# Three sets of low weight parts: from two engines to DVE alone

**Trace summary.** The page is one execution under the profiler, slowest core; times in us unless marked ns, Lnnn a source line. Parts: engine busy times, 40 slices in busy tenths (PEclk is TensorE's granted clock), DMA queues, the critical chain, the costliest instruction groups (busy, mean ns, idle before and its releaser), DMA issues.

```text
span 162.3 us, 2860 instructions; the slowest of 8 cores (161.5 to 162.8 us)
## 1 busy us (share of the span) xinstructions
PE 150.4 (93%) x1060; PEld 129.0 (79%) x1060; DVE 103.8 (64%) x166; ACT 75.8 (47%) x195; POOL 78.0 (48%) x68
## 2 busy tenths in 40 slices
PE   0289899999999999999999999999999999999893
PEld 0135799989698967697779999989999997877872
DVE  0302729758854561479998356867576598999543
ACT  3101258966937433209101648627191897691010
POOL 4100014060606060097962051978565699799940
PEclk9999999999999999999999999999999999999999
DMA  6899999999999999999999999999999981000001
GB/s 127 232 298 316 335 334 315 336 344 323 335 306 315 314 308 279 186 288 375 291 308 351 338 325 332 326 343 343 272 291 340 323 310 54 4 0 2 0 0 65
DMA packets 12590, 41.72 MB, mean 257 GB/s; under 512 B 1616, under 2 KB 2000, under 8 KB 12368
## 3 DMA queue, kind: packets, MB, share of 16 engines
q1 hardware_dynamic: 12576, 41.54, 81.5%
HBM read 41.28 MB, written 0.26 MB: 256 GB/s over the span
## 4 chain that ended last, share of the span: by engine, by line
PE 68%; DVE 14%; POOL 6%; issue 4%; DMA 4%; ACT 2%; SPq 0%; DVEq 0%; ACTq 0%
PE bank L329 31%; DVE WL L236 6%; PE bank L318 6%; DMA ring<-in_wSQ 4%; POOL WL L236 4%; PE bank L289 4%; PE bank L455 3%; PE bank L481 3%; PE bank L308 3%; PE bank L561 2%; PE bank L301 2%; PE bank L304 2%; PE bank L494 2%; PE bank L497 2%; PE bank L500 2%
## 5 line engine op out<-in xcount | busy, mean ns | idle before, releaser
L236 POOL TENSOR_TENSOR WL<-ring,WH 128x512 fp32r<-128x512 f32 x32 | 48.2, 1529 | 46.0 <-ACT WH L577 46.0
L236 DVE TENSOR_TENSOR WL<-ring,WH 128x512 fp32r<-128x512 f32 x32 | 33.5, 1073 | 1.5 <-ACT WH L577 1.5
L577 ACT ACTIVATE WH<-ring 128x1024 fp32r<-128x1024 f32 x32 | 31.8, 1049 | 0.0
L329 PEld LDWEIGHTS bank<-cT,ring 128*128 128x128 f32 x256 | 29.3, 192 | 1.0 <-issue 0.8
L329 PE MATMUL bank<-cT,ring 128*128 128x128 f32 x256 | 30.1, 276 | 0.0
L329 PE MATMUL bank<-xT,ring 128*128 128x128 f32 x256 | 29.8, 275 | 0.0
L329 PEld LDWEIGHTS bank<-xT,ring 128*128 128x128 f32 x256 | 29.4, 192 | 0.6 <-DVE V L707 0.3
L974 POOL TENSOR_TENSOR cP<-cP,crec 128x512 f32<-128x512 f32 x8 | 8.7, 1087 | 17.0 <-DVE crec L862 16.9
L577 ACT ACTIVATE KT<-bank 128x512 f32<-128x512 f32 x8 | 4.8, 599 | 20.3 <-PE bank L329 20.1
L605 ACT ACTIVATE sP<-sP,smax 128x128 f32<-128x128 f32 x32 | 12.4, 392 | 2.7 <-DVE smax L719 2.6
L652 ACT ACTIVATE cP<-cP,cmax 128x128 f32<-128x128 f32 x32 | 12.5, 392 | 2.6 <-DVE cmax L854 2.6
(11 more groups left out here) (117 smaller groups left out, 223.5 us busy)
## 6 DMA issues: line engine op xcount, KB each, us to landing
ring<-in_wK SPq DMA_DIRECT2D x16, 512.0 KB, 15.1
ring<-in_wV SPq DMA_DIRECT2D x16, 512.0 KB, 14.5
ring<-in_wQ SPq DMA_DIRECT2D x16, 512.0 KB, 17.0
ring<-in_wO SPq DMA_DIRECT2D x16, 512.0 KB, 17.8
pb<-in_posbias SPq DMA_DIRECT2D x8, 256.0 KB, 17.4
ring<-in_wSQ SPq DMA_DIRECT2D x2, 512.0 KB, 7.5
ring<-in_wSO SPq DMA_DIRECT2D x2, 512.0 KB, 16.4
ffn_w<-in_ffn SPq DMA_DIRECT2D x1, 1024.0 KB, 18.8
```

Of the source, the lines that this page charges most:

```text
L236: e_.tensor_tensor(chunk(WL[j % SETS], e, n), chunk(r, e, n), chunk(WH[j % SETS], e, n).bitcast(F32), ALU.subtract)\
L329: i = mm(chunk(out, h, P), chunk(r, e)[:, h * P:(h + 1) * P], chunk(rhs, e, P), start=(e, h) == (0, 0), stop=(e, h) == (EC - 1, GH - 1))
L577: return nc.scalar.activation(dst, src, ACT.Copy)
```

**Timings so far.**

| what | value |
|---|---|
| median of 3 runs | 165.43 us (165.31 to 165.7) |
| profiled execution, its time | 164.89 us |
| its span, slowest core | 162.8 us (cores 161.5 to 162.8) |
| granted TensorE clock | 1.000 on every core |
| PE busy (core of the page) | 150.4 us, 93% |
| DVE busy | 103.8 us, 64% |
| POOL busy | 78.0 us, 48% |
| low parts on POOL, L236 | 32, mean 1529 ns |
| low parts on DVE, L236 | 32, mean 1073 ns |

**Reference program.**

```python
h_q, h_k, h_v = x @ w_q.T, kv @ w_k.T, kv @ w_v.T
score = softmax(where(m, einsum('bqhd,bkhd->bhqk', h_q, h_k) + position_bias, -inf))
attn = einsum('bhqk,bkhd->bqhd', score, h_v).reshape(b, lq, H * DH)
out = hidden_states + attn @ w_out.T
...
x = x + layernorm(x) @ weight.T + bias + lora
```

**Patch.** The low parts of the output weights' sets 5, 6 and 7 (12 blocks of 128x512) are all made by DVE; POOL makes none of these. The waits on the two counters of low parts are recounted to match.

```diff
+ALONE = 3
...
         def wait_low(eng, w, h):
-            n = 2 * SPLITS.index(w) + h + 1
-            eng.wait_ge(w_lo_dve, n)
-            eng.wait_ge(w_lo_pool, n)
+            j = SPLITS.index(w)
+            shared = min(j, len(SPLITS) - ALONE)
+            eng.wait_ge(w_lo_dve, 2 * shared + 4 * (j - shared) + (h + 1) * (1 if j == shared < len(SPLITS) - ALONE else 2))
+            eng.wait_ge(w_lo_pool, min(2 * j + h + 1, 2 * (len(SPLITS) - ALONE)))
...
# DVE
             c_probs_out(last - 2)
             low(dve, v, ("O", 5), 0, w_lo_dve)
+            low(dve, v, ("O", 5), 1, w_lo_dve)
             c_reciprocal(last - 1)
             c_add_max(last)
             low(dve, v, ("O", 5), 2, w_lo_dve)
+            low(dve, v, ("O", 5), 3, w_lo_dve)
             c_out_lo(last - 2)
             c_probs_out(last - 1)
             c_reciprocal(last)
-            lows("O", 6)
+            for e in range(EC):
+                low(dve, v, ("O", 6), e, w_lo_dve)
             c_out_lo(last - 1)
             c_probs_out(last)
             low(dve, v, ("O", 7), 0, w_lo_dve)
+            low(dve, v, ("O", 7), 1, w_lo_dve)
             c_out_lo(last)
             low(dve, v, ("O", 7), 2, w_lo_dve)
+            low(dve, v, ("O", 7), 3, w_lo_dve)
...
# POOL
-            late = [(), (("O", 0),), (("O", 1),), (("O", 2),), (("O", 3),), (), (("O", 5),), (("O", 6), ("O", 7))]
+            late = [(), (("O", 0),), (("O", 1),), (("O", 2),), (("O", 3),), (), (), ()]
```

**Outcome.** The kernel now needs 0.77% more time.

The changed kernel takes 166.93 us as the median of its seven runs, against 165.43 us before. The ratio of the comparable runs is 1.0077, with a 95% interval of 1.0053 to 1.0102: it is slower by about 1.3 us. Three of the seven runs after and two of the seven before, all of 184.7 us or more, had cores of one die at a lower clock and are left out of the ratio; the medians of the others are 166.57 and 165.34 us.

What follows compares the result with a forecast made beforehand. TensorE was taken to bound the stretch, with DVE also without slack; +1.3 us of delay less 0.6 us for the lost wait on POOL gave about +0.6 or +0.7 us, so 166.0 us, between 165.5 and 166.6.

Steps and rivals of the forecast that it cites:

- DVE has no slack: Before TensorE's product with group 5's context low part: two more DVE subtractions ahead start it about 1.1 us later.
- DVE's small multiplication: In the next stretch on DVE: it gets back most of the 0.9 us it seems to have waited for POOL.
- The OTL of group 6: DVE's context low part, before at 147.19, starts near 148.5 behind +1.2 us of set 6; delay 1.3 us, no more.
- The wait on POOL at the end: At the last output product: TensorE's wait for POOL's last low part goes, winning about 0.6 us.
- The strongest way to the other side: Freeing POOL relieves DVE: twelve parts cost what six did, TensorE is delayed 0.4 us at most, giving 165.2 us.

**Why the forecast of "slower" was right and its size too small.**

The direction was right, with the right two waits. The size was not: I forecast +0.6 us, 166.0 us in all and at most 166.6. The time was 166.93 us, and by the ratio of 1.0077 the change cost 1.3 us, twice the forecast. The stretch from the start of TensorE's last Q projection to the end of its last matmul, about the last fifth of the kernel and all that the change touches, grew by 1.79 us, from 31.95 to 33.74 in the mean of the cores. Times below are of core 1; in its profile the stretch starts 0.30 us earlier after the change, which is added where the two are compared.

- **DVE has no slack: two subtractions more ahead of the OTL (low part of the context) of group 5 start TensorE's product 1.1 us later. Right.** Measured 1.13 us, with a wait of 0.87 us for DVE in it. With set 5 left shared between the engines this wait was gone.
- **DVE's small multiplication gets back most of its 0.9 us. Right.** It went from 1.09 to 0.23 us.
- **The OTL of group 6 starts near 148.5, the delay grows to 1.3 us and no more. This step failed.** On the clock of the kernel before it started at 149.81, and TensorE's product with it, after a wait of 1.48 us, came 2.63 us late. The forecast priced the two additional low parts of set 6 at the free pace, 0.6 us each, and put no new operation of POOL beside them. But POOL's instructions run in order, and what I took off it let the next one move up: the last step of the sum of feed-forward weights, 1.3 us of work that had run at 153.01, now started at 147.01 (146.71 in its own profile), right behind the normalisation, in the middle of those four low parts. They took 4.43 us. With that step alone held back until DVE had done the output product's addition, they took 3.33 us, TensorE's second wait fell from 1.48 to 0.39 us, and the stretch was 0.71 us longer than before instead of 1.79 (the kernel took 165.17 us, ratio 1.0006). The OTL then started at 148.72, near the forecast 148.5. So the forecast +0.6 or +0.7 us was that of a kernel in which POOL's next operation stays where it was.
- **The wait on POOL at the end goes, worth 0.6 us. Right in this kernel, 0.69 us, but TensorE also reached that point late.** With two of set 6's low parts moved behind the OTL it came earlier, and about 0.3 us of waiting was back, for DVE. With set 7 alone given to DVE nothing was won: its two low parts ahead of the last OTL took 3.45 us between a low part and the sum on POOL, TensorE waited 0.27 and 0.46 us for DVE, and the stretch was 0.65 us longer than before.
- **The strongest way to the other side, that freeing POOL relieves DVE more than counted, did not happen.** The twelve low parts took DVE 10.5 us where its six had taken 7.1, and only 0.9 us of that came back in the small multiplication. POOL was freed of six low parts and yet stood in DVE's way at the one place where it mattered.

The main cause of the measured outcome is thus two things in one place, ahead of the OTL of group 6 in DVE's order. The low parts that TensorE wants later stand in front of it: with two of set 6's moved behind it, and all twelve still on DVE, the second wait was gone and the stretch was 32.35 us against 33.74, a delay of 0.40 instead of 1.79 us. And POOL's sum, moved up by the change, makes them 1.1 us longer; this is what the forecast missed. These two are not to be added: either cure alone takes away most or all of the second wait, and the new order also takes the low parts out of the sum's way, so that the price of the order by itself was not measured. In both cases the first wait, 0.87 us, remains, less what is won at the end; with the sum held back 0.39 us of the second wait remain too.

How an operation of POOL lengthens one of DVE is visible in the durations: a low part costs DVE 0.6 us in sequence, and where POOL reads and writes the same memory it ends only about 0.55 us after POOL's operation has ended (138.92 to 140.53 in the kernel before, with POOL's step of the sum busy from 138.70 to 139.98; and a pair of low parts to 147.26, with the normalisation busy to 146.72). The Trainium skill, SBUF — State Buffer, "SBUF: two separate sides", describes this as "an **exclusive lock**, not a bandwidth split" on a port pair that the two engines share, held for a whole instruction, with a DVE operation of two SBUF inputs among those that need it, against a POOL operation that reads SBUF. The trace agrees for the low parts, which have two SBUF inputs, and DVE's 128x512 operations with one input in PSUM kept their 0.68 or 0.69 us throughout.

**What to carry to other kernels.**

When work is taken off an engine that runs in order, ask what its next instruction is and where that now lands; here a 1.3 us sum moved up by 6 us and hit the critical engine, and a single wait that held it back won 1.1 us of the stretch. An engine at a 64% share of busy time can have no slack at all in the stretch that counts: before giving it work, find the product that starts just as its input ends (143.53 after 143.40) and put the new work behind the making of that input, not ahead of it. And where two engines contend, price each operation by what runs beside it after the change, not before.

**What the runs showed of the hardware.**

A gap of 2.2 us on TensorE, with the engine busy for 7 us before it and busy again after it, was followed on seven of eight cores by a granted clock of 0.50 (the 1.2 GHz level) for about 3 us: eight 128x128 matmuls took 1.91 us in place of 1.05, and the stretch 34.98 us in place of the 33.41 of the core that kept its clock through the same gap. This is the kernel in which DVE makes the low parts of sets 6 and 7 alone. In its four executions 26 of the 32 cores show a mean clock of 0.99; the other six show 0.998 or 1.00. The gaps of 0.87 and 1.48 us in the changed kernel's profile left the clock at 1.00 on all eight cores up to their last matmul. In one other execution of that kernel one core shows a mean clock of 0.994, and no trace tells where it fell. Giving DVE the low parts of set 5 too costs 0.3 us at full clock (33.74 against 33.41), but made the stretch about 1.2 us shorter on the seven others. The likely reason is that it split one long gap into 0.87 and 1.48 us; no run varied the gap alone.
